# Attention and feed-forward on one core: the q and k parts go from SBUF straight into the stacks

## The chip, the cores and the metric

The kernel runs on one core of a Trainium2 chip. A core has five engines that run side by side, each in the order of its own program: TensorE (PE in the profile), VectorE (DVE), ScalarE (ACT), GpSimd (POOL) and SyncE (SP), which here only issues transfers (DMA). They wait for each other on semaphores. TensorE reads SBUF and writes PSUM; transfers move data between DRAM and SBUF, or within SBUF, on 16 DMA engines. The metric is the device time of one execution in microseconds (us).

## What is computed

Cross-attention with 8 heads over 16 batches, then a feed-forward layer with quantised activations and weights. The part that the change touches:

```python
qh = layernorm(x).reshape(16, 8, 8, 256)      # batch, head, d, l
kh = vh = ctx.reshape(16, 8, 8, 256)
qk = einsum('bhdq,bhdl->bhql', qh, kh) * scale
sm = softmax(qk, axis=-1)
ret = einsum('bhql,bhdl->bhdq', sm, vh)       # back to (16, 64, 256)
x = x + gamma * ret
# then x + ffn(layernorm(x)): gate, up, rms_norm, down, with rounded x and weights
```

## The kernel before

There are 8 tiles (`T`), of 128 rows each: two batches of 64 rows. Row 128 is (batch, head, d), with d (0 to 7) innermost. In a tile there are 16 (batch, head) pairs, `BH`, and TensorE contracts over d only. To use more of its rows, and to keep f32 accuracy with bf16 products, q and k are split into three bf16 parts each (`PARTS`): the first is the rounded value (L623, L625), `rest` is what it leaves (L298), the second is `rest` rounded (L632), the third what that leaves (L307). `k_parts` and `q_parts` hold them with 128 partitions, two tiles deep. A score product needs the 3 x 3 combinations of parts in one contraction: `k_stack` and `q_stack` have 72 partitions of (k part, q part, d) with all 16 heads' rows along the free dimension, and three further partitions for the row maxima; they are three tiles deep (`NBUF`).

The way from parts to stacks leads through DRAM. `store` (L290) writes a part of a tile to `k_scratch` or `q_scratch`, which reorders (head, d) into (d, head); six stores a tile. `load_k` and `load_q` (L320, L328) read them back, each part of k three times over, six loads of 24 partitions a tile. For tile 0 `load_first` (L336) does it in halves.

For each head pair TensorE makes a score product A (L435, two matmuls into `psA`), DVE takes the negative row maximum (L763); half a tile's maxima are split into three bf16 parts on POOL (L962 to L965), turned on TensorE (L481), copied by ACT (`mt`, L644) and sent by SP into the last three partitions of `q_stack` (L379). Fourteen heads later (`LAG`) the B product (L449) makes the transposed scores less the maximum, ACT the exponential (L608), and TensorE the outputs (L465). The feed-forward layer of a tile is interleaved with the heads of the next tiles. In tiles 0 and 1 the three weights are also prepared: absolute sum on ACT (L636), mean on TensorE and DVE (L487, L769), rounding on POOL and DVE (L954, L776), turning on TensorE (L501).

Each engine's program is written out over one counter `m`, two steps a head, 32 a tile; constants such as `SP_STORE` or `ACT_QK1` say at which `m` of a tile a step stands in its engine's program. No engine is paced by `m`: it goes on as soon as its waits are met, but never past a step that still waits. On SP the order in a tile is: first half's maxima (m = 20), six stores (21), second half's maxima (36), six loads (37); on ACT the late loads of `x` and `ctx` for tiles 3 to 7 stand at m = 19 of tile 0, just ahead of the copy of `mt` (20), and the loads of `w_up` and `w_down` at m = -4.

## Time and profile before

| | |
|---|---|
| two runs shown | 227.09 and 233.07 us, median 230.08 |
| profiled execution | 226.87 us, span of its instructions 225.1 |
| busy: PE, DVE, ACT, POOL | 165.9 (74%), 148.6 (66%), 135.0 (60%), 115.4 (51%) |
| chain that ended last | PE 32%, POOL 26%, DVE 12%, issue 10%, DMA 10%, ACT 6% |
| transfers | 19.95 MB in 15707 packets, 15.20 MB read from DRAM, 4.19 MB written |

Busy time is summed over the span. "Issue" is time in which an engine waited for nothing that the profile shows. The chain is followed back from the last instruction, at each step to what released it. The tiles' heads begin at 20.87 us; the last tile ends with a feed-forward layer of its own, from about 203 us, in which little overlaps. In the middle all four computing engines are busy for most of the time.

### The profile page before, as it was taken

What the parts mean: (1) busy time and instruction counts of PE and PEld (TensorE: products, weight loads), DVE (VectorE), ACT (ScalarE), POOL (GpSimd) and SP (SyncE); (2) the same over time, 40 slices, a digit from 0 to 9 for tenths busy, and PEclk for the clock granted to TensorE, in tenths of its full rate; (3) what the DMA queues carried; (4) which work ended last, traced back from release to release, by engine and by line L of the source; (5) the groups of instructions that cost most, each with busy time, mean ns of one, the idle gap of its engine ahead of it and who ended that gap; (6) DMA issues with size and microseconds to landing.
All of it is one profiled execution on the core that took longest, in us unless ns stands there. A gap on an engine that the chain in (4) does not pass through costs nothing.

```text
span 225.1 us, 4319 instructions
## 1 busy us (share of the span) xinstructions
PE 165.9 (74%) x1382; PEld 95.9 (43%) x1382; DVE 148.6 (66%) x284; ACT 135.0 (60%) x274; POOL 115.4 (51%) x290
## 2 busy tenths in 40 slices
PE   0002573389769969898988989889989996973792
PEld 0002261255355534555455555455646643522332
DVE  2301755153937685998898799799899886246282
ACT  3105055273446666868868987886975977871432
POOL 4308632323252163767686677586457438447140
PEclk9999995556679996999999999999999999997589
DMA  6746799705821154116406414431610000000000
GB/s 155 238 102 176 239 244 202 215 1 111 150 55 40 37 149 90 47 49 147 117 5 159 101 48 122 110 83 50 153 37 5 0 28 7 1 22 3 23 0 23
DMA packets 15707, 19.95 MB, mean 89 GB/s; under 512 B 2597, under 2 KB 14005, under 8 KB 14677
## 3 DMA queue, kind: packets, MB, share of 16 engines
q1 hardware_dynamic: 11397, 14.43, 26.3%
q10 hardware_dynamic: 4288, 5.24, 8.8%
q8 instruction: 11, 0.18, 0.3%
q14 instruction: 11, 0.09, 0.1%
HBM read 15.20 MB, written 4.19 MB: 86 GB/s over the span
## 4 chain that ended last, share of the span: by engine, by line
PE 32%; POOL 26%; DVE 12%; issue 10%; DMA 10%; ACT 6%; ACTq 2%; POOLq 0%; DVEq 0%
PE psO L465 6%; PE psA L435 6%; PE psB L449 5%; POOL hw L317 5%; POOL hq L1020 3%; DMA q_stack<-mt 3%; PE psG L538 3%; DMA k_stack<-k_scratch 3%; DMA k_scratch<-k_parts 3%; DVE h L855 2%; PE psG L575 2%; PE psG L501 2%; DVE mneg L763 2%; DVE gu L844 2%; ACT th L679 2%
## 5 line engine op out<-in xcount | busy, mean ns | idle before, releaser
L763 DVE TENSOR_REDUCE mneg<-psA 128x2 f32<-128x512 f32 x128 | 82.2, 678 | 27.2 <-PE psA L435 27.1
L608 ACT ACTIVATE probs<-psB 128x512 f32<-128x512 f32 x128 | 73.3, 596 | 25.2 <-PE psB L449 24.4
L435 PE MATMUL psA<-k_stack,q_stack 72*128 72x256 bf16 x256 | 52.9, 294 | 21.4 <-DMA k_stack<-k_scratch 20.9
L449 PE MATMUL psB<-q_stack,k_stack 75*128 75x256 bf16 x256 | 51.0, 284 | 6.9 <-DMA q_stack<-mt 4.8
L435 PEld LDWEIGHTS psA<-k_stack,q_stack 72*128 72x128 bf16 x256 | 22.6, 103 | 35.8 <-issue 29.1
L465 PE MATMUL psO<-probs,vt 128*32 128x256 f32 x512 | 36.2, 403 | 1.0 <-ACT probs L608 1.0
L449 PEld LDWEIGHTS psB<-q_stack,k_stack 75*128 75x128 bf16 x256 | 23.2, 101 | 20.7 <-DMA q_stack<-mt 5.9
L317 POOL TENSOR_TENSOR hw<-h,lnw 128x512 f32<-128x512 f32 x15 | 19.2, 1278 | 20.6 <-DVE h L855 12.4
L465 PEld LDWEIGHTS psO<-probs,vt 128*32 128x32 f32 x512 | 13.8, 113 | 14.7 <-issue 8.4
L844 DVE SCALAR_TENSOR_TENSOR gu<-th,psG 128x512 f32<-128x512 f32 x15 | 10.3, 688 | 9.7 <-ACT th L679 9.7
L679 ACT ACTIVATE th<-psG,tscale 128x512 f32<-128x512 f32 x15 | 10.3, 688 | 7.6 <-PE psG L538 7.5
L307 POOL TENSOR_TENSOR k_parts<-rest,k_parts 128x256 bf16<-128x256 f32 x7 | 4.7, 669 | 14.5 <-ACT k_parts L632 14.5
L954 POOL TENSOR_SCALAR w_sb<-w_sb,winv 128x2048 f32<-128x2048 f32 x3 | 5.9, 1967 | 11.1 <-DVE winv L772 11.1
L855 DVE TENSOR_TENSOR h<-psU,gu 128x512 f32<-128x512 f32 x15 | 10.4, 691 | 0.5
L863 DVE TENSOR_REDUCE h_max<-hw 128x1 f32<-128x1024 f32 x8 | 9.7, 1211 | 1.4 <-POOL hw L317 1.4
L538 PE MATMUL psG<-wgT,aT 128*128 128x512 bf16 x30 | 9.9, 412 | 0.6 <-ACT aT L670 0.5
L575 PE MATMUL psG<-wdT,hT 128*128 128x256 bf16 x64 | 9.1, 289 | 1.6 <-ACT hT L703 1.2
L703 ACT ACTIVATE hT<-psG 128x1024 bf16<-128x1024 f16 x7 | 7.1, 1019 | 5.1 <-PE psG L554 5.1
L538 PE MATMUL psU<-wgT,aT 128*128 128x512 bf16 x30 | 9.8, 412 | 0.1
L501 PE MATMUL psG<-ident,w_sb 128*128 128x128 f32 x24 | 6.5, 426 | 4.4 <-DVE w_sb L776 4.0
L888 DVE SCALAR_TENSOR_TENSOR y_sb<-psG,yscale,x 128x256 f32<-128x256 f32 x8 | 3.9, 484 | 7.4 <-PE psG L575 7.4
L623 ACT ACTIVATE k_parts<-c_sb 128x256 bf16<-128x256 f32 x7 | 2.9, 420 | 9.5 <-issue 9.5
(134 smaller groups left out, 256.7 us busy)
## 6 DMA issues: line engine op xcount, KB each, us to landing
k_stack<-k_scratch SPq DMA_DIRECT2D x21, 192.0 KB
q_stack<-q_scratch SPq DMA_DIRECT2D x21, 192.0 KB
q_scratch<-q_parts SPq DMA_DIRECT2D x24, 64.0 KB, 2.5
k_scratch<-k_parts SPq DMA_DIRECT2D x21, 64.0 KB, 2.2
w_sb<-in_L_ffn_w_gate_dram ACTq DMA_DIRECT2D x1, 1024.0 KB, 7.6
w_sb<-in_L_ffn_w_up_dram ACTq DMA_DIRECT2D x1, 1024.0 KB, 6.2
w_sb<-in_L_ffn_w_down_dram ACTq DMA_DIRECT2D x1, 1024.0 KB, 16.1
out_dram<-y_sb SPq DMA_DIRECT2D x8, 128.0 KB, 1.9
```

The lines of the kernel that those rows point to most:

```text
L317: eng.tensor_tensor(hw[:, half], h[:, half], lnw[:, half], ALU.mult).then_inc(s_hw, 1)
L435: mm = pe.matmul(psA[n % A_BANKS][:, qt * L:(qt + 1) * L], q_stack[0:STACK, t % NBUF, bh, qt * P:(qt + 1) * P], k_stack[0:STACK, t % NBUF, ...
L449: mm = pe.matmul(psB[b % 2][:, lt * L:(lt + 1) * L], k_stack[:, t % NBUF, bh, lt * P:(lt + 1) * P], q_stack[:, t % NBUF, bh, :], start=Tru ...
L465: mm = pe.matmul(psO[32 * j:32 * (j + 1), half * L:(half + 1) * L], vt[:, t % 2, lt, half * GROUP + j, par, :], probs[:, (GROUP * g + j) % ...
L501: mm = pe.transpose(bank[:, j * P:(j + 1) * P], src, ident[:, :])
L538: mm = pe.matmul(bank[:, :], aT[:, kc, :], wgT[:, w, kc, c * 512:(c + 1) * 512], start=(kc == 0), stop=(kc == KC - 1))
L575: mm = pe.matmul(banks[BANK_DOWN][:, 0:L], hT[:, ic, :], wdT[:, ic, :], start=(ic == 0), stop=(ic == IC - 1))
L608: act.activation(probs[:, b % RING, :], psB[b % 2][:, :], ACT.Exp, scale=SCALE).then_inc(s_exp, 1)
L679: act.activation(th[:, c, :], gate_up(u, c)[0][:, :], ACT.Tanh, scale=tscale[:, 0:1]).then_inc(s_th, 1)
L763: dve.tensor_reduce(mneg[:, k % MBUF, QT * (bh % HALF):QT * (bh % HALF + 1)], psA[n % A_BANKS][:, :].rearrange("p (q l) -> p q l", q=QT), ...
L844: dve.scalar_tensor_tensor(out=gu[:, c, :], in0=th[:, c, :], scalar=1.0, in1=gate_up(u, c)[0][:, :], op0=ALU.add, op1=ALU.mult).then_inc(s ...
L855: dve.tensor_tensor(h[:, c * 512:(c + 1) * 512], gate_up(u, c)[1][:, :], gu[:, c, :], ALU.mult).then_inc(s_h, 1)
```

## The change

The scratch tensors in DRAM go, and with them `store`, `load_k`, `load_q` and `load_first`. The rows of a tile are now loaded as (d, batch and head), d outermost, so that the 16 heads of one d lie in 16 neighbouring partitions; the output is stored in the same order, and the places that turned (head, d) around are adapted: `on`, the source of the `vt` copies, the turning of `on`. `load_part` copies one part of one tile, 128 partitions x 256 (64 KB), from `k_parts` or `q_parts` into 8 partitions of a stack, 16 x 256 each, and does so three times, for the three places of that part: 9 transfers for k and 9 for q. All 18 count on one semaphore per stack buffer, and TensorE waits for all of them before a tile's first score product.

The order changes with it. In a tile SP now has: first half's maxima (m = 20), nine K transfers for the tile after the next (26), second half's maxima (36), nine Q transfers (36). For tile 0 the 18 transfers are shared by SP (12) and ACT (6); tile 1's K goes out on ACT, nine transfers ahead of the first absolute sum; `w_gate` is issued behind ACT's six. The late loads move to SP, one tile each, at m = 21 to 25, and `w_down` to m = 21 on ACT. The statistics of `x` are taken in three groups instead of two. Weight rounding, products, exponentials and the feed-forward layer are as before.

```diff
-SP_STORE, SP_LOAD, SP_OUT = -43, -27, 119
-ACT_W, ACT_LATE = -4, 19
+SP_LOAD_K, SP_LOAD_Q, SP_OUT = -38, -28, 119
+ACT_W = (-4, 21)
+SP_LATE = (21, 22, 23, 24, 25)
...
-POOL_INIT, DVE_STATS = 46, 45
+STATS = {-32: range(1, 2), 0: range(2, 3), 45: range(3, 8)}
...
-    q_scratch = nc.dram_tensor("q_scratch", (T, DH, PARTS, BH, L), BF16, kind="Internal").ap()
-    k_scratch = nc.dram_tensor("k_scratch", (T, DH, PARTS, BH, L), BF16, kind="Internal").ap()
-    x_rows = x.rearrange("(g b) d l -> g (b d) l", g=T)
...
+    x_rows = x.rearrange("(g b) (h d) l -> g d (b h) l", g=T, d=DH)
...
+        def load_part(eng, t, k, c, copies=range(PARTS)):
+
+            eng.wait_ge((s_p1, s_p2, s_p3)[c], 2 * t + k + 1)
+            for r in copies:
+                block = (PARTS * c + r, PARTS * r + c)[k]
+                eng.dma_start((k_stack, q_stack)[k][DH * block:DH * (block + 1), t % NBUF],
+                              (k_parts, q_parts)[k][:, t % 2, c, :]).then_inc(s_stack[t % NBUF], DMA)
...
-                if t:
-                    if t >= NBUF:
-                        sp.wait_ge(s_b, BH * (t - NBUF + 1))
-                    if t == 1:
-                        sp.wait_ge(s_stack[0], 2 * PARTS * DMA)
-                    load_k(sp, t)
-                    load_q(sp, t)
...
+                for k, r in ((0, SP_LOAD_K), (1, SP_LOAD_Q)):
+                    t = tile_at(m, r)
+                    if t:
+                        if t >= NBUF:
+                            sp.wait_ge(s_b, BH * (t - NBUF + 1))
+                        if (t, k) != (1, 0):
+                            for c in range(PARTS):
+                                load_part(sp, t, k, c)
...
+                if m in SP_LATE:
+                    t = EARLY + SP_LATE.index(m)
+                    sp.dma_start(x_sb[:, t, :], x_rows[t]).then_inc(s_x[t], DMA)
+                    sp.dma_start(c_sb[:, t, :], ctx_rows[t]).then_inc(s_c[t], DMA)
...
-                    src = banks[BANK_CTX][:, 0:LT * P].rearrange("p (a b i d) -> p a b i d", a=LT, i=2, d=DH)
+                    src = banks[BANK_CTX][:, 0:LT * P].rearrange("p (a d b i) -> p a b i d", a=LT, i=2, d=DH)
```

How the order of instructions changes is best seen at three places. First ACT's program from its start: the copies of tile 0's parts, the load of `w_gate` and the stores of k. Before:

```order
L582 ACTIVATE k_parts<-c_sb 128x256 [waits ctx_loaded0]
L293 DMA k_scratch<-k_parts 16x8x256 [waits first_part]
L353 DMA w_sb<-in_L_ffn_w_gate_dram 128x8x256
L587 ACTIVATE k_parts<-rest 128x256 [waits first_rest]
L293 DMA k_scratch<-k_parts 16x8x256 [waits second_part]
L591 ACTIVATE q_parts<-xhat 128x256 [waits xhat_made]
```

And now, on ACT, from the load of `w_gate`, which stands behind the four copies and ACT's six q transfers, to the first absolute sum (`unused,wsum<-w_sb`), with tile 1's copies between:

```order
L324 DMA w_sb<-in_L_ffn_w_gate_dram 128x8x256
L579 ACTIVATE k_parts<-c_sb 128x256 [waits ctx_loaded1]
L581 ACTIVATE q_parts<-xhat 128x256 [waits xhat_made]
L586 ACTIVATE k_parts<-rest 128x256 [waits first_rest]
L586 ACTIVATE q_parts<-rest 128x256 [waits first_rest]
L318 DMA k_stack<-k_parts 8x16x256 [waits first_part]
L318 DMA k_stack<-k_parts 8x16x256 x2
L318 DMA k_stack<-k_parts 8x16x256 [waits second_part]
L318 DMA k_stack<-k_parts 8x16x256 x2
L318 DMA k_stack<-k_parts 8x16x256 [waits third_part]
L318 DMA k_stack<-k_parts 8x16x256 x2
L593 ACTIVATE unused,wsum<-w_sb 128x2048 [waits w_loaded0]
```

The load of `w_gate` stood behind ACT's first copy; it now stands behind its six q transfers, and nine K transfers of tile 1 stand between it and the absolute sum that reads it. Before, three stores of k and six half loads of the stack stood on ACT ahead of that sum.

Second, SP's program around the two halves of tile 0's maxima (`q_stack<-mt`). Before:

```order
L379 DMA q_stack<-mt 3x16x128 [waits max_rows_copied]
L293 DMA k_scratch<-k_parts 16x8x256 [waits first_part]
L293 DMA q_scratch<-q_parts 16x8x256 [waits first_part]
L293 DMA k_scratch<-k_parts 16x8x256 [waits second_part]
L293 DMA q_scratch<-q_parts 16x8x256 [waits second_part]
L293 DMA k_scratch<-k_parts 16x8x256 [waits third_part]
L293 DMA q_scratch<-q_parts 16x8x256 [waits third_part]
L379 DMA q_stack<-mt 3x16x128 [waits max_rows_copied]
```

And now, on SP, from the last of five pairs of loads of `x` and `ctx`, which follow the first half's maxima, to the second half's:

```order
L364 DMA x_sb<-in_x_dram 128x1x256
L365 DMA c_sb<-in_ctx_dram 128x1x256
L318 DMA k_stack<-k_parts 8x16x256 [waits first_part]
L318 DMA k_stack<-k_parts 8x16x256 x2
L318 DMA k_stack<-k_parts 8x16x256 [waits second_part]
L318 DMA k_stack<-k_parts 8x16x256 x2
L318 DMA k_stack<-k_parts 8x16x256 [waits third_part]
L318 DMA k_stack<-k_parts 8x16x256 x2
L328 DMA k_stack<-one_rows 3x16x256
L350 DMA q_stack<-mt 3x16x128 [waits max_rows_copied]
```

Between the halves there were six stores; now there are ten loads (five such pairs), nine K transfers and the ones. In later tiles the ten loads and the ones are gone from there, and nine K transfers remain where the six stores were.

Third, SP's program at its start, where tile 0's stack is filled. Before, behind six loads of `x` and `ctx`, it had three stores of q and six half loads of the stack:

```order
L293 DMA q_scratch<-q_parts 16x8x256 [waits first_part]
L293 DMA q_scratch<-q_parts 16x8x256 [waits second_part]
L293 DMA q_scratch<-q_parts 16x8x256 [waits third_part]
L347 DMA q_stack<-q_scratch 24x2048 [waits q_stored0]
L347 DMA q_stack<-q_scratch 24x2048 x5
```

And now, behind one load of `ctx` and one of `x`:

```order
L318 DMA k_stack<-k_parts 8x16x256 [waits first_part]
L318 DMA k_stack<-k_parts 8x16x256 x2
L336 DMA c_sb<-in_ctx_dram 128x1x256
L318 DMA k_stack<-k_parts 8x16x256 [waits second_part]
L318 DMA k_stack<-k_parts 8x16x256 x2
L318 DMA k_stack<-k_parts 8x16x256 [waits third_part]
L318 DMA k_stack<-k_parts 8x16x256 x2
L318 DMA q_stack<-q_parts 8x16x256 [waits third_part]
L318 DMA q_stack<-q_parts 8x16x256 x2
```

A wait for stores to come back from DRAM (`q_stored0`) has gone, and each part is sent as soon as it is made.

## Rows read from the trace of the kernel before

**Rows 1.** Timeline, 0 to 32 us: start, duration, engine, line, [idle before]

```profile
1.63 0.43 SPq L363 DMA_DIRECT2D c_sb<-in_ctx_dram  x1
...
2.89 0.42 ACT L582 ACTIVATE k_parts<-c_sb 128x256 bf16<-128x256 f32 x1 [0.89 <-DMA c_sb<-in_ctx_dram]
...
5.88 0.42 ACT L591 ACTIVATE q_parts<-xhat 128x256 bf16<-128x256 f32 x1 [0.64 <-DVE xhat L739]
...
16.79 0.42 ACT L623 ACTIVATE k_parts<-c_sb 128x256 bf16<-128x256 f32 x1 [9.51 <-issue]
...
19.02 1.89 ACT L636 ACTIVATE unused<-w_sb 128x2048 f32<-128x2048 f32 x1
...
20.87 1.01 PE L435 MATMUL psA<-k_stack,q_stack 72*128 72x256 bf16 x4 [20.87 <-DMA k_stack<-k_scratch]
...
21.68 0.42 PE L487 MATMUL psG<-wsum,ones 128*128 128x1 f32 x2
...
22.70 0.15 DVE L769 TENSOR_SCALAR wmean<-psG 128x1 f32<-128x1 f32 x1
```

**Rows 2.** Chain of waits in order of time: start, duration, what

```profile
34.98 7.80 DMA q_stack<-mt
...
123.07 0.44 ACT vt L720 x2
```

**Rows 3.** Timeline of 32 to 75 us

```profile
33.11 1.53 ACTq L616 DMA_DIRECT2D c_sb<-in_ctx_dram  x1
...
34.69 0.27 ACT L644 ACTIVATE mt<-psU 48x128 bf16<-48x128 bf16 x1 [1.39 <-issue]
...
34.86 1.90 ACT L636 ACTIVATE unused<-w_sb 128x2048 f32<-128x2048 f32 x1
...
42.83 0.61 PE L449 MATMUL psB<-q_stack,k_stack 75*128 75x256 bf16 x2 [4.83 <-DMA q_stack<-mt]
...
45.68 1.90 ACT L636 ACTIVATE unused<-w_sb 128x2048 f32<-128x2048 f32 x1
...
56.34 0.38 PE L449 MATMUL psB<-q_stack,k_stack 75*128 75x256 bf16 x2
...
64.15 0.66 PE L501 MATMUL psU<-ident,w_sb 128*128 128x128 f32 x4 [1.73 <-ACT vt L720]
```

**Rows 4.** Timeline of 120 to 140 us: SP's queue and PE

```profile
128.55 0.38 PE L449 MATMUL psB<-q_stack,k_stack 75*128 75x256 bf16 x2
...
134.59 0.78 SPq L379 DMA_DIRECT2D q_stack<-mt  x1
...
137.76 0.38 PE L449 MATMUL psB<-q_stack,k_stack 75*128 75x256 bf16 x2
```

**Rows 5.** Instructions that touch `q_scratch`: ns, min/median/max

```profile
L293 SPq DMA_DIRECT2D q_scratch<-q_parts x24: 536/597/1148, 6.3 to 148.0; - x24
```

**Rows 6.** Transfers of 171-174 us, tenths of 16 engines, 40 slices

```profile
DMA  0000000000000000000000022100000007000000
```

**Rows 7.** Queues of 0-4, 26-36, 143-153, 171-174 us: packets, MB, share

```profile
q1 hardware_dynamic: 580, 0.53, 47.5%
q10 hardware_dynamic: 893, 1.62, 58.9%
q1 hardware_dynamic: 1097, 0.72, 28.2%
q1 hardware_dynamic: 51, 0.01, 1.8%
```

**Rows 8.** Page, part 6: KB each, us from issue to landing

```profile
w_sb<-in_L_ffn_w_gate_dram ACTq DMA_DIRECT2D x1, 1024.0 KB, 7.6
w_sb<-in_L_ffn_w_down_dram ACTq DMA_DIRECT2D x1, 1024.0 KB, 16.1
```

**Rows 9.** Timeline of SP's queue: two merged issues of `mt`

```profile
171.28 9.08 SPq L379 DMA_DIRECT2D q_stack<-mt  x2
```

**Rows 10.** Page, part 2: TensorE's granted clock, tenths, 40 slices

```profile
PEclk9999995556679996999999999999999999997589
```

More of the change, by code:

```diff
@@ L195, in build @@
         banks = (psG, psU)
-        s_x = [sem(f"x_loaded{i}") for i in range(EARLY + 1)]
-        s_c = [sem(f"ctx_loaded{i}") for i in range(EARLY + 1)]
+        s_x = [sem(f"x_loaded{i}") for i in range(T)]
+        s_c = [sem(f"ctx_loaded{i}") for i in range(T)]
         s_w = [sem(f"w_loaded{i}") for i in range(3)]
@@ L288, in w_copied @@
             return (s_wTd, on_dve) if k in WB_ON_DVE else (s_wT, k + 1 - on_dve)
-        def store(eng, t, k, c):
-            src, dst, done = ((k_parts, k_scratch, s_kst[c]), (q_parts, q_scratch, s_qst))[k]
-            eng.dma_start(dst[t, :, c].rearrange("d b l -> b d l"), src[:, t % 2, c, :]).then_inc(done[t % 2], DMA)
         def first_rest(eng, t, k):
@@ L361, in _ @@
         def _(sp):
-            for t in range(EARLY):
-                sp.dma_start(c_sb[:, t, :], ctx_rows[t]).then_inc(s_c[t], DMA)
-                sp.dma_start(x_sb[:, t, :], x_rows[t]).then_inc(s_x[t], DMA)
-            for c in range(PARTS):
-                sp.wait_ge((s_p1, s_p2, s_p3)[c], 2)
-                store(sp, 0, 1, c)
-            sp.wait_ge(s_qst[0], PARTS * DMA)
-            load_first(sp, 1, 0)
-            load_first(sp, 1, 1)
+            sp.dma_start(c_sb[:, 0, :], ctx_rows[0]).then_inc(s_c[0], DMA)
+            sp.dma_start(x_sb[:, 1, :], x_rows[1]).then_inc(s_x[1], DMA)
+            load_part(sp, 0, 0, 0)
+            sp.dma_start(c_sb[:, 1, :], ctx_rows[1]).then_inc(s_c[1], DMA)
+            load_part(sp, 0, 0, 1)
+            load_part(sp, 0, 0, 2)
+            load_part(sp, 0, 1, 2)
+            sp.dma_start(x_sb[:, 2, :], x_rows[2]).then_inc(s_x[2], DMA)
+            sp.dma_start(c_sb[:, 2, :], ctx_rows[2]).then_inc(s_c[2], DMA)
             sp.wait_ge(s_rows, 1)
@@ L427, in _ @@
                     t, i, bh = unit(n)
-                    if n == 0:
-                        pe.wait_ge(s_first, 2 * PARTS * DMA)
-                    elif i == (0 if t else HALF):
-                        pe.wait_ge(s_stack[t % NBUF], 2 * PARTS * DMA * (t // NBUF + 1))
+                    if i == 0:
+                        stack_loaded(pe, t)
                     if n >= A_BANKS:
@@ L472, in _ @@
                     take(BANK_CTX, s_vt, 2 * (t + 1))
-                    pe.wait_ge(s_c[min(t, EARLY)], DMA)
+                    pe.wait_ge(s_c[t], DMA)
                     for lt in range(LT):
@@ L632, in _ @@
                         act.activation((k_parts, q_parts)[k][:, t % 2, 1, :], rest[:, k, :], ACT.Copy).then_inc(s_p2, 1)
+                    if t == 1:
+                        for c in range(PARTS):
+                            load_part(act, t, 0, c)
                 if m in ACT_WS:
@@ L746, in _ @@
                 n, after = divmod(m, 2)
-                if m in (2 * FIRST, DVE_STATS):
-                    tiles = range(1, EARLY) if m == 2 * FIRST else range(EARLY, T)
-                    for t in range(tiles[0], min(tiles[-1], EARLY) + 1):
+                if m in STATS:
+                    tiles = STATS[m]
+                    for t in tiles:
                         dve.wait_ge(s_x[t], DMA)
```

98 lines of the change are left out of this document (25 added, 73 removed).

## The prediction

> **What bounds the kernel now.** I read the chain of waits first, then the timeline of its two long pieces, then one steady tile, then the transfers. The chain holds only two long transfer waits. The first is the start: TensorE's first score product stands still until 20.87 us, until `k_stack` has come back from DRAM [rows 1]. The second is a single transfer of 12 KB, the row maxima `mt` into `q_stack`, which is given 7.80 us of the chain at 34.98 [rows 2] because the late loads of `x` and `ctx`, five tiles of 128 KB each, were issued just ahead of it [rows 3]. From tile 2 on no transfer is on the chain; the reader is to see there that the maxima's second half is issued at 134.59 and its first reader, a B product, starts at 137.76 [rows 4], so transfers have a few microseconds to spare. What the change can give therefore lies in tiles 0 and 1; what it can take lies in every tile.
>
> **The unit price.** Each of the 18 transfers of a tile moves 64 KB into 8 partitions. Issue: the stores of before take the same 64 KB from the same tiles and cost SP 0.60 us (median 597 ns) [rows 5]; the transfer of `mt`, SBUF to SBUF into 3 partitions, costs 0.78 [rows 4]. Packets: 51 of `mt` (256 B) cost 0.018 x 16 x 3.0 / 51 = 17 ns; 1097 of the store stretch (mostly 512 B to DRAM) 0.282 x 16 x 10 / 1097 = 41 ns; 580 of the first loads (mostly 1 KB) 52 ns; the weights 0.589 x 16 x 10 / 1.62 MB = 58 ns a KB [rows 7]. The new packets are 512 B, SBUF to SBUF: twice 17 is 34 ns, which I take, between 17 and 41. With 16 packets on each of 8 engines one transfer drains in 0.54 us (0.27 to 0.66), just under its issue.
>
> The Trainium skill, "DMA: Bandwidth & Descriptors", section on why a DMA increments its semaphore by 16, says that the slowest dimension of both sides decides how many engines serve a transfer, the largest number up to 16 dividing both. It gives 3 for `mt`, and the trace agrees with its digit of 2; it gives 8 for the new transfers and for the `x`, `ctx` and output transfers with their new (d, head) order. It speaks against the change: with 16 engines the sum below would come out at 220.8 (nothing given back behind the B products, no longer last store), with 8 at 222.0.
>
> **Start.** Removed: six stores and the six half loads behind them. `k_parts` is made at 3.31 [rows 1]; SP then issues 12 transfers and one load, 12 x 0.60 + 0.43 = 7.6, until 11.0. The drain of all 18 and three loads on the same 8 engines is 18 x 0.54 + 3 x 16 x 0.052 = 12.3, from about 4.9 to 17.2. Either is ahead of 20.87, so the first products stop being last. But the next of that stretch is late: the absolute sum of `w_gate`, at 19.02 [rows 1], which everything up to the maxima waits for. ACT now does, after its query part at 6.30, six transfers and one copy (3.6 + 0.4), and only then issues `w_gate`, at 10.3. It lands 7.6 later [rows 8] at 17.9, or, behind all of the above, 64 x 58 ns = 3.7 later than 17.2, at 20.9. ACT itself makes tile 1's parts (16.79 to 19.02, 2.2 us), then issues nine transfers (5.4): 10.3 + 0.8 (the dearest issue in these rows, for 1 MB) + 2.2 + 5.4 = 18.7. I take the middle, 19.8, which is 0.8 late. Against it, the two score reductions that stood between the sum and the mean are done early: the sum's product ended at 22.10 and the mean began at 22.70, 0.6 saved. Net **+0.2**: scores that begin almost 4 us earlier are worth nothing.
>
> **The wait of 7.80 us.** The late loads leave ACT (1.53 us of issue for L616, with ACT's copy of `mt` then 1.39 behind nothing else) [rows 3]: I take 1.0 of the 1.39, so `mt` is issued at 34.98 + 0.2 - 1.0 = 34.2 with idle engines. Alone it takes 1.75 (171.28, last packets by 173.03) [rows 6, 9], with its semaphore 2.0: there at 36.2. What ends last then is ACT: it issues `w_down` (0.6) and does the absolute sum of `w_up`, which began at 34.86 [rows 3], at 34.7 (34.86 + 0.2 - 1.0 + 0.6). It ends at 36.6; a mean's product and one score pair later, for which I take 1.1, the B products start at 37.7 instead of 42.83: **-5.1**.
>
> **What is late next.** SP issues ten loads of 128 KB right behind `mt`, then nine K transfers and the ones, then the second half of `mt`, all in one queue. On the 8 engines, from 36.4: loads 10 x 16 x 52 ns = 8.3, `w_down` 16 x 4 x 58 ns = 3.7, K 4.9, ones 0.5, less 1.0 for `w_down`'s head start: 52.8, and the second half is there at 53.5. Its reader stood at 56.34, 13.5 behind the first B product [rows 2, 3]; at 37.7 + 13.5 = 51.2 it would be asked for. So 2.3 of the 5.1 are given back there: -2.8. In that stall DVE and POOL go on with what followed it in before (POOL's and DVE's steps to tile 1's `vt`, for which TensorE waits until 64.15, 7.8 later [rows 3]), so part returns. Bound above: nothing is recovered beyond the -5.1. Bound below: `w_down`, issued at 34.5 and there 7.6 later at 42.1, holds the third absolute sum, which stood at 45.68; the 18.5 from there to 64.15 then end at 60.6, **-3.6**. Between the two I take -4.3. Part of tile 0 ran at half clock: the granted clock falls to half in slices 7 to 9 (33.8 to 50.6) [rows 10], behind and through TensorE's standing idle. With the idle of 4.83 us ahead of 42.83 gone I expect 1.0 more; with a new idle before 53.5 not all of it.
>
> **Steady tiles.** SP issues 18 transfers instead of 6 stores and 6 loads: 10.8 us. Cover: the K transfers start when the last B product of the old tile ends, 128.93, and nine end at 134.33; the maxima follow at 134.59 [rows 4]. Nothing lost, with 0.26 us of margin. Strided access, in the two ACT copies into `vt` (0.44 together [rows 2]) and the normalisation, moves the same elements: I take 0; if it doubled, 0.44 a tile, 3 us in seven tiles, which the range holds. The last store on 8 engines takes 8 more packets of 52 ns: **+0.4**.
>
> Sum against the profiled execution (226.87; span 225.1, 1.77 around it): -4.3 - 1.0 + 0.4 = -4.9, **222.0 us**. The two runs shown are 227.09 and 233.07; the profiled one stands by the faster, and their median, 230.08, is 1.4% above it.
>
> **The rivals.**
> *The loads collide less* (26%): if transfers spread over 16 engines or new packets cost 17 ns, the second half of `mt` is there before 51.2, the -5.1 stays, and if TensorE set the pace from 42.83 to the end of the half clock at 50.6 [rows 10], half of these 7.8 us comes back: 226.87 - 5.1 - 3.9 + 0.4 = 218.3. For it: `mt` itself had 17 ns. Against: the ten loads are DRAM reads at 52 ns whatever the new packets cost.
> *The wait only moves* (18%): if the ten loads are served ahead of `w_down`, it lands 8 us later, the third sum returns to 45.68 or beyond, and the second half of `mt` to 56: 226.87 + 0.4 = 227.3. For it: `w_down` took 16.1 in before under such loads [rows 8]. The start alone giving nothing is already in the sum.
> *Slower: the maxima queue behind K in every tile* (12%). Place: SP, between 128.93 and 134.59. The reader at 137.76 less 2.0 needs the issue by 135.76, so nine transfers may take 6.8 us, 0.76 each. Each 0.1 beyond, by issue or by drain (16 packets), costs 0.9 a tile in six tiles, 5.4 us. It decides from 0.85, where it has eaten the 4.9 of the sum; at 0.95 the time is 222.0 + 10.5 = 232.5. For it: `mt`'s own issue is 0.78, and 52 ns a packet would be 0.83. Against: 0.60 and 41 ns for the same 64 KB in the stores.
>
> **How the numbers follow.** My forecast has 44% (219.5 to 224.5), the better case 26% (214.5 to 219.5), the moved wait 18% (224.5 to 229), the slow one 12% (above). The range 214.5 to 229 leaves out the slow case and a little below. Two per cent of 226.87 is 4.5 us, about what a measurement of this kernel can tell from no change; 222.3 divides my forecast. Faster: 0.26 + 0.6 x 0.44 = 0.52; slower, above 231.4, most of the last case: 0.11; within: 0.37.
>
> **What would show it.** First scores near 17 us, but the absolute sum of `w_gate` still at 19 to 21; the first B product near 37.7; a TensorE idle of some 2 us before the ninth B product, ended by `mt`; transfer share at about half of 16 engines under the new transfers; issue of each near 0.60; the distance from one first half of `mt` to the next unchanged in later tiles. The forecast is wrong if the nine K issues take over 6.8 us, if the ninth B product stands over 5 us, or if `w_gate` lands after 22.

## The result and the profile after

The change makes the kernel slower: a median of 259.82 us (253.3 to 265.62, 11 runs) against 231.13 for the kernel before (10 runs) on the same chip, a ratio of 1.1264 with a 95% interval of 1.111 to 1.1418. The profiled execution takes 254.85 us with a span of 253.0, that is 27.9 more than the 225.1 before. The forecast was 222.0, and its range ended at 229. Ratios, here and below, compare the faster executions of both kernels, medians take all of them, and the profiles of e7_clear, e9_abs, e10_k1_late and e12_quiet are of slower ones.

The page of the kernel after: busy time by engine, the transfers' bytes per slice, the queues (packets, MB, share of 16 engines), bytes of DRAM, the chain's shares by engine, two groups (busy us, mean ns | idle before and what ended it), and one transfer (KB, us to landing).

```profile
PE 173.2 (68%) x1382; PEld 99.2 (39%) x1382; DVE 149.3 (59%) x284; ACT 136.7 (54%) x274; POOL 116.4 (46%) x294
...
q1 hardware_dynamic: 21929, 12.27, 31.2%
...
HBM read 5.77 MB, written 1.05 MB: 27 GB/s over the span
...
PE 35%; DMA 26%; SPq 11%; POOL 9%; DVE 7%; issue 6%; ACT 3%; ACTq 1%; POOLq 0%; DVEq 0%
...
L402 PE MATMUL psA<-k_stack,q_stack 72*128 72x256 bf16 x256 | 55.5, 306 | 30.7 <-DMA q_stack<-q_parts 29.7
L416 PE MATMUL psB<-q_stack,k_stack 75*128 75x256 bf16 x256 | 52.8, 292 | 17.1 <-DMA q_stack<-mt 15.1
...
w_sb<-in_L_ffn_w_gate_dram ACTq DMA_DIRECT2D x1, 1024.0 KB, 18.0
```

The computing engines are about as busy as before; what grew is waiting. Reads from DRAM fell from 15.20 to 5.77 MB and writes from 4.19 to 1.05, and yet transfers hold 26% of the chain instead of 10%, and SP's queue, which was nowhere among its leaders, 11%. TensorE waits 15.1 us for the maxima ahead of B products (`L416`) and 29.7 for the first stack. Both are waits for transfers within SBUF.

The chain of waits of the kernel after, in order of time (start, duration, what), where [rows 2] had one long wait for `mt`:

```profile
10.96 18.02 DMA w_sb<-in_L_ffn_w_gate_dram
...
31.03 16.51 DMA w_sb<-in_L_ffn_w_up_dram
...
86.26 6.25 DMA q_stack<-mt
...
108.74 6.25 DMA q_stack<-mt
...
132.69 6.35 DMA q_stack<-mt
...
156.66 3.99 DMA q_stack<-mt
...
175.59 6.00 DMA q_stack<-mt
```

The old wait of 7.80 at the start is gone from the chain, as the change meant it to be. In its place stand two landings, `w_gate` with 18 us and, issued behind its absolute sum, `w_up` with 16.5 (6.2 in the kernel before); then a wait of some 6 us for the maxima in one tile after another. The absolute sum of `w_up` begins at 47.56, TensorE stands 3.70 us for it, and the first B product comes at 50.77 instead of 42.83. The timeline of the kernel after (start, duration, engine, line) shows the start and a later tile:

```profile
14.38 14.43 ACTq L318 DMA_DIRECT2D k_stack<-k_parts  x9
...
17.73 5.36 SPq L328 DMA_DIRECT2D k_stack<-one_rows  x2
...
29.00 1.91 ACT L593 ACTIVATE unused<-w_sb 128x2048 f32<-128x2048 f32 x1 [14.21 <-DMA w_sb<-in_L_ffn_w_gate_dram]
...
29.70 1.01 PE L402 MATMUL psA<-k_stack,q_stack 72*128 72x256 bf16 x4 [29.70 <-DMA q_stack<-q_parts]
...
31.32 0.43 DVE L709 BATCH_NORM_STATS2 stats<-x_sb 128x6 f32<-128x256 f32 x1 [22.45 <-DMA x_sb<-in_x_dram]
...
44.95 0.78 SPq L350 DMA_DIRECT2D q_stack<-mt  x1
...
80.29 5.91 SPq L318 DMA_DIRECT2D k_stack<-k_parts  x9
...
86.26 0.77 SPq L350 DMA_DIRECT2D q_stack<-mt  x1
...
92.56 0.61 PE L416 MATMUL psB<-q_stack,k_stack 75*128 75x256 bf16 x2 [4.07 <-DMA q_stack<-mt]
```

At the start two rows show issues that are held up, which I read as full queues: nine issues take ACT 14.43 us, 1.60 each, and two small transfers take SP 5.36; in the later tile an issue takes 0.655 (5.91 for nine at 80.29). The first scores come at 29.70, not 20.87. VectorE, which reduces them to maxima, stands until 31.32 for `x` of tile 2, whose statistics come first in its order. The first maxima are issued at 44.95, not 34.98. In the steady tile the nine K transfers leave SP on time, in 5.91 us, and the maxima are issued right behind them; only their landing is late, 6.3 us after their issue, and the B product stands for 4.07. Around their wait the transfers look like this (10 us from 80; digits in tenths of 16 engines, 40 slices, then the queue; then one microsecond of it in the windows view: us, busy time and count of each engine, the granted clock, the DMA share and GB/s):

```profile
DMA  0000002824535655666556665766566656665566
...
q1 hardware_dynamic: 1181, 0.57, 49.4%
...
88.00:89.00 1.00, 0.47 (x3) 0.11 (x2) 0.96 (x4) 0.76 (x2) 0.37 (x1) 1.00 0.63 62
```

From 83 us on the digits stay at 5 to 7, and yet only 61 or 62 GB/s pass in each microsecond from 84 to 91 (59 over the 10 us, whose first 1.5 are empty). At 61 GB/s one transfer of 64 KB takes **1.07 us**, 16 packets of **67 ns** on each of eight engines. The queue's row gives the same as a mean, 0.494 x 16 x 10 us / 1181 = 67 ns. The share of 0.63 is more than eight engines' worth, but in the trace 8 to 14 packets are under way at any instant from 84 to 90 us and never fewer than eight, which fits eight engines that never rest. The stall costs the clock too. In the windows view the 8 us from 90 read:

```profile
90.00:98.00 8.00, 5.44 (x37) 3.00 (x38) 2.26 (x5) 3.34 (x9) 4.12 (x14) 0.57 0.63 70
```

TensorE stood until 92.56, and the clock granted in this stretch is 0.57, just above the lower of its two levels (1.2 GHz), against 1.00 in the 10 us before it.

The 27.9 us add up by the issues of the first half of `mt`. The start costs 44.95 - 34.98 = 10.0. From there to tile 1 the kernel after gets 1.2 back (33.1 us against 34.3). From the first half of tile 1's maxima (78.06 against 69.26) to that of tile 6's (188.23 against 161.70) it takes 110.2 instead of 92.4: **17.7** in five tiles, 3.7 to 5.2 in four of them and 0.2 in one, where the maxima landed in 3.99 us; why was not followed up. Nor was the end, which costs 1.4.

### The profile page after: what moved, and what is told of

Same layout as the page of the kernel before. It is cut to its first block, busy times and chain, and to the rows that moved or that the text cites. A ratio compares the mean times of both kernels' runs of the same rounds, so it can differ in the third digit from the quotient of the medians.

```text
span 253.0 us, 4359 instructions
## 1 busy us (share of the span) xinstructions
PE 173.2 (68%) x1382; PEld 99.2 (39%) x1382; DVE 149.3 (59%) x284; ACT 136.7 (54%) x274; POOL 116.4 (46%) x294
## 3 DMA queue, kind: packets, MB, share of 16 engines
q1 hardware_dynamic: 21929, 12.27, 31.2%
HBM read 5.77 MB, written 1.05 MB: 27 GB/s over the span
## 4 chain that ended last, share of the span: by engine, by line
PE 35%; DMA 26%; SPq 11%; POOL 9%; DVE 7%; issue 6%; ACT 3%; ACTq 1%; POOLq 0%; DVEq 0%
DMA q_stack<-mt 11%; SPq L318 11%; PE psO L432 8%; DMA w_sb<-in_L_ffn_w_gate_dram 7%; DMA w_sb<-in_L_ffn_w_up_dram 7%; PE psB L416 7%; PE psA L402 6%; PE psG L542 4%; PE psG L505 2%; PE psU L505 2%; POOL hw L306 2%; ACTq L318 1%; POOL hq L976 1%; DMA x_sb<-in_x_dram 1%; PE psU L442 1%
## 5 line engine op out<-in xcount | busy, mean ns | idle before, releaser
L720 DVE TENSOR_REDUCE mneg<-psA 128x2 f32<-128x512 f32 x128 | 81.9, 677 | 27.2 <-PE psA L402 27.2
L402 PE MATMUL psA<-k_stack,q_stack 72*128 72x256 bf16 x256 | 55.5, 306 | 30.7 <-DMA q_stack<-q_parts 29.7
L416 PE MATMUL psB<-q_stack,k_stack 75*128 75x256 bf16 x256 | 52.8, 292 | 17.1 <-DMA q_stack<-mt 15.1
L402 PEld LDWEIGHTS psA<-k_stack,q_stack 72*128 72x128 bf16 x256 | 23.9, 108 | 46.0 <-issue 37.9
L432 PE MATMUL psO<-probs,vt 128*32 128x256 f32 x512 | 38.6, 424 | 1.0 <-ACT probs L568 1.0
L416 PEld LDWEIGHTS psB<-q_stack,k_stack 75*128 75x128 bf16 x256 | 23.8, 103 | 31.2 <-DMA q_stack<-mt 17.6
L709 DVE BATCH_NORM_STATS2 stats<-x_sb 128x6 f32<-128x256 f32 x7 | 2.6, 417 | 22.5 <-DMA x_sb<-in_x_dram 22.5
L593 ACT ACTIVATE unused<-w_sb 128x2048 f32<-128x2048 f32 x3 | 5.7, 1907 | 16.8 <-DMA w_sb<-in_L_ffn_w_gate_dram 14.2
L542 PE MATMUL psG<-wdT,hT 128*128 128x256 bf16 x64 | 11.3, 335 | 1.6 <-ACT hT L660 1.2
L874 POOL TENSOR_SCALAR rstd<-mv 128x1 f32<-128x1 f32 (+1 forms) x3 | 0.6, 195 | 25.0 <-DVE mv L712 25.0
## 6 DMA issues: line engine op xcount, KB each, us to landing
w_sb<-in_L_ffn_w_up_dram ACTq DMA_DIRECT2D x1, 1024.0 KB, 16.5
```

The costliest lines, as they stand in the source:

```text
L402: mm = pe.matmul(psA[n % A_BANKS][:, qt * L:(qt + 1) * L], q_stack[0:STACK, t % NBUF, bh, qt * P:(qt + 1) * P], k_stack[0:STACK, t % NBUF, ...
L416: mm = pe.matmul(psB[b % 2][:, lt * L:(lt + 1) * L], k_stack[:, t % NBUF, bh, lt * P:(lt + 1) * P], q_stack[:, t % NBUF, bh, :], start=Tru ...
L432: mm = pe.matmul(psO[32 * j:32 * (j + 1), half * L:(half + 1) * L], vt[:, t % 2, lt, half * GROUP + j, par, :], probs[:, (GROUP * g + j) % ...
L542: mm = pe.matmul(banks[BANK_DOWN][:, 0:L], hT[:, ic, :], wdT[:, ic, :], start=(ic == 0), stop=(ic == IC - 1))
L720: dve.tensor_reduce(mneg[:, k % MBUF, QT * (bh % HALF):QT * (bh % HALF + 1)], psA[n % A_BANKS][:, :].rearrange("p (q l) -> p q l", q=QT), ...
```

## Experiments

The theory after the result (A): eight destination partitions side by side share too narrow a way into SBUF, so that the eight engines hold each other up. The rivals: the transfers are slow by their number (18 issues, 128 packets each), or it is not their drain at all but SP's order.

**e1_spread: the same transfers, the eight rows 9 partitions apart.** Both stacks get the same new order of rows, so each product adds up the same terms.

```diff
-    eng.dma_start((k_stack, q_stack)[k][DH * block:DH * (block + 1), t % NBUF],
+    eng.dma_start((k_stack, q_stack)[k][block:STACK:PARTS * PARTS, t % NBUF],
```

> The kernel after the change, with one line altered: the rows of both stacks are numbered d * 9 + block instead of block * 8 + d, so that the 8 destination partitions of a transfer lie 9 apart instead of side by side. Same transfers, same 8 destination partitions each, same packets. In the changed kernel nine K transfers are issued in 5.9 us but the 12 KB of maxima behind them land 6.3 us after their issue, so a transfer drains in about 1.07 us. Theory A (side-by-side partitions share a narrow way into SBUF): the drain falls to 0.65 us or less, the wait for the second half of the maxima behind K goes from about 6.3 to 2 us, the first score product comes at 18 to 20 us instead of 29.7, and the time falls from 255 to 225 to 232 us. Theory B (8 engines at about 67 ns a packet, wherever it lands): nothing changes, drain 1.07, time 253 to 257.

Measured: 230.91 us median (10 runs), ratio to the kernel before 0.9956 (0.9889 to 1.0023), span of the profiled execution 225.8. Its page, the same queue:

```profile
q1 hardware_dynamic: 21929, 12.27, 20.2%
```

The same 21929 packets and 12.27 MB took 31.2% of 253.0 us before the edit, 57.6 ns a packet on the whole program's mean, and take 20.2% of 225.8 now, 33.3. In the steady stretch from 80 to 90 us it is 29 ns (0.235 x 16 x 10 / 1289) instead of 67. Its timeline:

```profile
14.31 0.68 SPq L340 DMA_DIRECT2D x_sb<-in_x_dram  x1
...
21.78 1.01 PE L402 MATMUL psA<-k_stack,q_stack 72*128 72x256 bf16 x4 [21.78 <-DMA q_stack<-q_parts]
...
36.07 0.38 ACTq L324 DMA_DIRECT2D w_sb<-in_L_ffn_w_down_dram  x1
36.36 0.77 SPq L350 DMA_DIRECT2D q_stack<-mt  x1
...
41.64 0.61 PE L416 MATMUL psB<-q_stack,k_stack 75*128 75x256 bf16 x2 [2.00 <-DMA q_stack<-mt]
...
78.42 0.75 SPq L350 DMA_DIRECT2D q_stack<-mt  x1
...
80.85 0.39 PE L416 MATMUL psB<-q_stack,k_stack 75*128 75x256 bf16 x2 [0.64 <-DMA q_stack<-mt]
```

The 6 us waits are gone: maxima issued at 78.42 are read at 80.85. Number and size of the transfers, their issue and their order are untouched, so their place in SBUF alone made 27.2 us of span (253.0 to 225.8), start included. But the gain that I had forecast is not there either: the first B product comes at 41.64, 1.2 ahead of the 42.83 before [rows 3], not 5.

**e2_half and e3_third: fewer bytes, or fewer transfers, from tile 3 on.** e2_half copies only the first half of each row there, e3_third only the first of three copies, so both leave the rest of those stacks stale.

```diff
-    eng.dma_start((k_stack, q_stack)[k][DH * block:DH * (block + 1), t % NBUF],
-                  (k_parts, q_parts)[k][:, t % 2, c, :]).then_inc(s_stack[t % NBUF], DMA)
+    n = L if t < NBUF else L // 2
+    eng.dma_start((k_stack, q_stack)[k][DH * block:DH * (block + 1), t % NBUF, :, 0:n],
+                  (k_parts, q_parts)[k][:, t % 2, c, 0:n]).then_inc(s_stack[t % NBUF], DMA)
```

```diff
-    for r in copies:
+    for r in (copies if t < NBUF else copies[0:1]):
```

> From tile 3 on each of the 18 transfers moves only the first half of each row: 256 B packets instead of 512, as many packets on as many engines (the second half of the rows is left as the buffer's earlier tile had it). Theory A, bytes into neighbouring partitions are what counts: the drain of one transfer halves, from 1.07 to about 0.55 us, which is under its issue of 0.655; the wait behind K falls to about 2 us, and tiles 3 to 7 take 18.7 to 19.5 us each instead of 21 to 24. Theory B, a fixed cost for each packet: drain stays near 1.0, tiles stay at 21 to 24 us. The start, tiles 0 to 2, is unchanged under both.

> From tile 3 on only the first of the three copies of each part is transferred: 6 transfers a tile instead of 18 (the other two thirds of the stack rows are left as an earlier tile had them). This takes away two thirds of the drain and leaves everything else of the change. If the drain of the stack transfers is the whole of the loss in later tiles, these tiles return to the 18.7 us of the kernel before and the B products no longer wait for the maxima; about 12 us are gained from tile 3 on, 240 to 244 us in all. If something else in later tiles (strided copies into vt, the output on 8 engines, the new waits) costs time, they stay above 19.5 us.

Measured, one run each: 239.99 and 242.25 us. In both, first halves of the maxima then follow each other by 18.7 us, as in the kernel before (117.65 to 136.38 in e2_half, 120.26 to 138.98 in e3_third), while the start stays as late as after the change (45.51 and 44.85). So the loss in later tiles is the drain's whole, and it goes by bytes: e2_half has all 18 issues and all 128 packets of each. Half the bytes at one transfer per 0.655 us ask for 50 GB/s, less than the 61 that pass side by side; all of them ask for 100.

**e4_k_behind: the maxima ahead of K.** K of the next tile is issued behind the second half of the maxima, in front of q.

```diff
-SP_LOAD_K, SP_LOAD_Q, SP_OUT = -38, -28, 119
+SP_LOAD_K, SP_LOAD_Q, SP_OUT = -28, -28, 119
```

> The nine K transfers of a tile stand behind the second half of the maxima instead of ahead of it (SP_LOAD_K -28 instead of -38), just ahead of the nine Q transfers. Nothing is left out. If only the place in the queue matters, the maxima land 2 us after their issue and the tiles return to about 18.7 us: 238 to 244 us. If the drain is the bound, 18 transfers of 1.07 us are 19.3 us and more than a tile of 18.7: the first half of the maxima or the stack itself comes late instead, and the time stays at 248 to 256.

Measured: 296.99 us, ratio 1.2876 (1.2746 to 1.3006), worse than any theory expected. From its chain of waits:

```profile
130.57 9.44 DMA q_stack<-mt
...
160.78 10.22 DMA q_stack<-mt
```

The wait was not removed but given to the other half: the first half of the next maxima now stands behind 18 transfers in one row and lands 9 to 10 us after its issue, in a tile of about 30 us. Whatever stands first on SP, one tile's stack has 18 x 1.07 = 19.3 us to drain, longer than a tile of 18.7.

**e5_step3, e8_step8, e11_step2: how far apart is enough.** The rows of a transfer lie 3, 8 or 2 partitions apart, so within 22, 57 or 15 partitions (in the last two, the ninth block lies side by side).

```diff
# e5_step3
-    block = (PARTS * c + r, PARTS * r + c)[k]
-    eng.dma_start((k_stack, q_stack)[k][DH * block:DH * (block + 1), t % NBUF],
+    a, b = ((c, r), (r, c))[k]
+    eng.dma_start((k_stack, q_stack)[k][REP * a + b:REP * (a + 1):PARTS, t % NBUF],
# e8_step8
+    rows = slice(block, STACK - DH, DH) if block < DH else slice(STACK - DH, STACK)
+    eng.dma_start((k_stack, q_stack)[k][rows, t % NBUF],
# e11_step2
+    pair, odd = divmod(block, 2)
+    first = 2 * DH * pair + odd
+    rows = slice(first, first + 2 * DH - 1, 2) if block < DH else slice(STACK - DH, STACK)
+    eng.dma_start((k_stack, q_stack)[k][rows, t % NBUF],
```

> The change's kernel with one line edited: the eight rows of a transfer lie 3 partitions apart (rows 24a + 3d + b) instead of side by side. With rows side by side a packet of the drain took 67 ns (0.494 of 16 engines over 10 us for 1,181 packets), with rows 9 apart 29 ns. Theory A (each group of four neighbouring partitions has one way in, so what counts is how many of the eight rows fall into one group: four side by side, one at 9 apart, two at 3 apart): 67 / 2 = about 34 ns a packet, 16 packets = 0.54 us a transfer, less than the 0.655 us of its issue, so the drain is hidden and the time is that of the kernel with rows 9 apart, 230 to 233 us. Rival (distance itself counts, the spread over 24 partitions lies between 8 and 64): about 50 ns, 0.8 us a transfer, nine K transfers end 1.3 us later than their issue, maxima behind them wait in every tile, 238 to 244 us.

> The change's kernel with the rows of eight of the nine blocks 8 partitions apart (rows block + 8d); the ninth block lies side by side in rows 64 to 71. Theory A as for 3 apart, with nothing shared between groups: eight rows in eight groups of four, 29 ns a packet for eight blocks, 67 for the ninth, about 33 on the mean. Theory B (rows 32 partitions apart also share a way, so rows 0 and 32, 8 and 40, ... meet): two rows to a way as at 3 apart, 34 ns, with the ninth about 38 on the mean. Either way below the issue of 0.655 us but for the last block's 1.07 us: 231 to 235 us. By the Trainium skill, SBUF - State Buffer, section Door 1: The DMA port swizzle, partitions 32 apart do share a port, and a port carries 27.2 GB/s, which would make an estimate of 38 ns for two 512 B rows at a time.

> The change's kernel with the eight rows of a transfer 2 partitions apart (rows 16 times the pair of blocks + odd + 2d; the ninth block side by side in rows 64 to 71), so that each of four neighbouring groups of four partitions takes two of the eight rows. At 3 and at 8 apart a packet took 28 to 29 ns, as at 9 apart, with 34 expected; side by side (four rows to a group) 67. Theory A (a group of four passes some 30.6 GB/s, which is 4 x 512 B in 67 ns, so two rows to a group need 33 ns): about 33 ns where the eight engines are full, at the start, some 120 GB/s there instead of 150 to 165, first scores 1 to 2 us later than the 21.8 of rows 9 apart; later tiles hidden behind the issue: 228 to 233 us. Rival B (two rows to a group cost nothing): 28 to 29 ns and 150 to 165 GB/s at the start, 226 to 231 us. Rival C (what counts is the stretch of partitions, 16 here against 24 and 64): 45 ns or more, 235 to 245 us.

Measured, one run each: 226.49, 227.34 and 225.96 us. The queue of each from 80 to 90 us, in this order:

```profile
q1 hardware_dynamic: 1275, 0.60, 22.8%
```

```profile
q1 hardware_dynamic: 1335, 0.62, 23.7%
```

```profile
q1 hardware_dynamic: 1138, 0.54, 20.3%
```

That is 28.6, 28.4 and 28.5 ns a packet, the same as at 9 apart. At the crowded start, between 13 and 20 us, all queues together moved 210, 204 and 209 GB/s, against 221 at 9 apart and 128 side by side, and the first scores came at 22.64, 23.14 and 21.69, against 21.78 and 29.70. The rival that mere distance counts is out: a stretch of 15 partitions is about as good as one of 64. My own 33 to 38 ns for two rows in a group of four missed as well, but they asked the wrong question. One transfer per 0.655 us wants 100 GB/s; over the two groups that eight rows side by side touch that is 50 each, over the four groups of e11_step2 25 each. The rate that passed side by side, 61 GB/s over two groups, is 30.6 for one. A group with 25 to carry need not slow down. This fits all five arrangements (and e2_half, with 25 for each of two groups), but the size of a group is argued from the fit, not shown. The Trainium skill, "SBUF — State Buffer", section "Door 1: The DMA port swizzle", says that four neighbouring partitions share one of 16 ports and that a transfer into partitions 0 to 3 reached 27.6 GB/s; eight side by side are two ports there, an estimate of 55 GB/s from that page, and the 61 measured here are a tenth above it. The same section puts partitions 32 apart on one port; e8_step8, which has such rows, shows no cost of it, but with four ports left to it need not.

**e6_first and e7_clear: why e1_spread doesn't win at the start.** In e1_spread VectorE's first maxima wait for `x` of tile 2, which stands last in SP's row (14.31), and stack 0 lands 7 us behind its last issue. e6_first puts `w_gate` and `x` of tile 2 in front of all stack transfers; e7_clear also moves the late loads ahead of the maxima.

```diff
+    sp.dma_start(x_sb[:, 2, :], x_rows[2]).then_inc(s_x[2], DMA)      # behind x_sb[:, 1, :], instead of behind the stack
+    load_w(act, 0)                                                    # behind x_sb[:, 0, :], instead of behind load_part(act, 0, 1, 1)
-ACT_W = (-4, 21)                     # e7_clear alone
-SP_LATE = (21, 22, 23, 24, 25)
+ACT_W = (-4, 8)
+SP_LATE = (8, 9, 10, 11, 12)
```

> The kernel with rows 9 apart (e1_spread), and two loads moved to the front: w_gate right behind x of tile 0 on ScalarE's queue instead of behind its six transfers of q, x of tile 2 right behind x of tile 1 on SP instead of behind the stack's twelve. In e1_spread the first scores came at 21.78 us though the last transfer of stack 0 was issued by 14.3, the DMA share in between was about 0.55 (eight of 16 engines full), and VectorE's first maxima waited for x of tile 2 until 22.73. Theory: the removal of the DRAM round trip bought nothing at the start because these 24 transfers of 64 KB stand on eight engines together with w_gate, and x of tile 2 stands last; with the two loads in the empty first 8 us the first scores come at 16 to 18 us, the first B at 36 to 38, the span falls by 4 to 5 us: 225 to 228 us, ratio to before 0.975 to 0.985. Rival: w_gate in front holds up x and c of tile 0, first scores at 20 us or later: 230 to 234 us.

> e6_first with the late loads issued earlier in the order: w_down at step 8 instead of 21 on ScalarE, x and c of tiles 3 to 7 at steps 8 to 12 instead of 21 to 25 on SP, so that they stand ahead of the first maxima (step 20) and not with them. In e1_spread these maxima took 5.24 us to land beside w_down and the late loads, against 2.4 us in a quiet stretch. Theory: another 2 to 3 us less than e6_first, 222 to 226 us, ratio to before 0.965 to 0.975. Rival: 2.3 MB more ahead of the maxima push back w_up or K of tile 1, and nothing is won: as e6_first.

Measured: e6_first 1.0151 of the kernel before (1.01 to 1.0201), e7_clear 0.9934 (0.9869 to 0.9999). Neither theory's gain came. In e7_clear `w_down`, issued at 25.73, landed only 14.8 us later, and the maxima went out before that: issued at 37.87, they were read at 43.30, again 5.4 us later. The timeline of e6_first:

```profile
14.07 7.65 ACTq L318 DMA_DIRECT2D k_stack<-k_parts  x9
...
19.61 1.01 PE L402 MATMUL psA<-k_stack,q_stack 72*128 72x256 bf16 x4 [19.61 <-DMA q_stack<-q_parts]
...
21.77 1.91 ACT L593 ACTIVATE unused<-w_sb 128x2048 f32<-128x2048 f32 x1 [7.29 <-issue]
...
23.82 0.58 PE L454 MATMUL psG<-wsum,ones 128*128 128x1 f32 x2 [3.20 <-ACT unused L593]
```

Scores come 2.2 us earlier than in e1_spread, but ACT, busy with nine issues that take 7.65 us, starts the absolute sum of `w_gate` only at 21.77, 7.29 us idle, and TensorE waits 3.20 for it at 23.82. The transfers had not been the only ones late: their issue blocks the engine that issues them. What e6_first loses later, 2.6 us by the second half of tile 2's maxima, was not followed up.

**e9_abs and e10_k1_late: the two causes taken away.** Both stand on e6_first. e9_abs sets the absolute sum ahead of the nine issues; e10_k1_late also moves these nine behind the landing of stack 0.

```diff
-ACT_WS, PE_W, DVE_W, POOL_WQ, DVE_WQ = (-8, 22, 34), (3, 26, 38), (3, 26, 38), (4, 27, 39), (8, 32, 44)
+ACT_WS, PE_W, DVE_W, POOL_WQ, DVE_WQ = (-10, 22, 34), (3, 26, 38), (3, 26, 38), (4, 27, 39), (8, 32, 44)
# e10_k1_late alone: from behind tile 1's parts to behind load_w(act, 1), which waits for stack 0
-                    if t == 1:
-                        for c in range(PARTS):
-                            load_part(act, t, 0, c)
+                    if k == 1:
+                        for c in range(PARTS):
+                            load_part(act, 1, 0, c)
```

> e6_first with one number changed: ScalarE's pass over w_gate stands at step -10 instead of -8, ahead of the nine K transfers of tile 1 that ScalarE issues. In e6_first w_gate had landed by 10.2 us and the first scores came at 19.61, but ScalarE was busy with those nine issues until 21.72 (7.65 us of it held back by the full queue), so the pass began at 21.77 and TensorE, which waits for its sums after two units, stood from 20.6 to 23.82; the first maxima came at 35.74. Theory: with the pass at 14 us this wait is gone, the first maxima are issued at 31.5 to 32.5, the time falls by 3 to 4 us to 224 to 228 (ratio to before 0.975 to 0.985). Rival: another wait follows at once (tile 1's K, w_up, the late loads that collide with the maxima), and the first B stays at 40 us or later: 229 to 233 us.

> e9_abs with ScalarE's nine K transfers of tile 1 moved behind the wait for stack 0 and the issue of w_up. In e1_spread and e6_first, from the end of w_gate to the first scores, the DMA share stood near 0.55 at 130 to 160 GB/s: eight of 16 engines full. Theory (stack 0's last parts, issued by 14.5 us, share these eight engines with tile 1's K): the first scores come at 17 to 18 us instead of 19.6, and with e9_abs's order the first maxima at 29.5 to 31; time 222 to 226 us, ratio 0.965 to 0.98. Rival (stack 0 is late by the queue's own row, K of tile 1 in the other queue takes nothing from it): first scores at 19 to 20 us, and K of tile 1 late for step 32: as e9_abs or 1 to 2 us worse.

Measured: 223.9 us (ratio 0.985, 0.9716 to 0.9984) and 224.44 (0.983, 0.9694 to 0.9966). Both lie far below the kernel after and 1.5 to 1.7% below the kernel before, with intervals that only just leave out no change; between them there is nothing to tell. The timeline of e9_abs has the first scores at

```profile
20.39 1.01 PE L402 MATMUL psA<-k_stack,q_stack 72*128 72x256 bf16 x4 [20.39 <-DMA q_stack<-q_parts]
```

and that of e10_k1_late reads:

```profile
18.80 1.01 PE L402 MATMUL psA<-k_stack,q_stack 72*128 72x256 bf16 x4 [18.80 <-DMA q_stack<-q_parts]
...
32.31 0.38 ACTq L324 DMA_DIRECT2D w_sb<-in_L_ffn_w_down_dram  x1
32.60 0.77 SPq L350 DMA_DIRECT2D q_stack<-mt  x1
...
37.95 0.61 PE L416 MATMUL psB<-q_stack,k_stack 75*128 75x256 bf16 x2 [2.06 <-DMA q_stack<-mt]
```

The two profiles run alike until the last transfer of stack 0 has been issued, at 13.7 us in both, so K of tile 1, in ACT's queue, very likely took the 1.6 us from stack 0 in SP's; it is one profile each. The Trainium skill, "DMA: Bandwidth & Descriptors", section "Issuing engines are not separate DMA queues", says that transfers of all issuing engines interleave on the same 16 engines, and the 1.6 us agree with it. The first maxima are issued at 34.12 in e9_abs and 32.60 in e10_k1_late, against 35.74 in e6_first; each is 1.6 us later than the latest that was expected. The first B product of e10_k1_late, at 37.95, is 4.9 us earlier than before the change. The 5.3 us that the maxima take to land are left: `w_down` was issued 0.29 us ahead of them.

**e12_quiet: the late loads behind the maxima.**

```diff
-ACT_W = (-4, 21)
-SP_LATE = (21, 22, 23, 24, 25)
+ACT_W = (-4, 24)
+SP_LATE = (37, 38, 39, 40, 41)
```

> e10_k1_late with the late loads behind the maxima instead of beside them: w_down at step 24 instead of 21, x and c of tiles 3 to 7 at steps 37 to 41 instead of 21 to 25. In e10_k1_late w_down was issued at 32.31 us, 0.29 ahead of the first maxima, which took 5.30 us to land. Theory (the maxima stand behind w_down's packets on the same engines): they land in 2.2 to 3 us, the first B comes 2 to 3 us earlier, at 35 to 36 us, and the time falls by 1 to 3 us to 221 to 223 (ratio 0.965 to 0.98). Rival: the late loads are only late elsewhere (x of tiles 3 to 7 for the statistics of step 45, w_down for ScalarE's pass of step 34) and nothing is won: 223 to 226 us.

Measured: 237.71 us (4 runs, median, 233.7 to 239.68), against 230.75 for the kernel before. Its timeline, once more:

```profile
36.48 0.77 SPq L350 DMA_DIRECT2D q_stack<-mt  x1
...
39.29 0.63 PE L416 MATMUL psB<-q_stack,k_stack 75*128 75x256 bf16 x2
...
66.89 1.73 DVE L709 BATCH_NORM_STATS2 stats<-x_sb 128x6 f32<-128x256 f32 x5 [11.23 <-DMA x_sb<-in_x_dram]
```

The maxima, issued at 36.48, were read at 39.29: 2.8 us instead of 5.3, as the theory had it. The first B product still came 1.3 us later than in e10_k1_late and not 2 to 3 earlier, as the maxima were issued 3.9 later: this execution's first scores came at 22.76 instead of 18.80, though the two programs are the same up to there. One execution's start can differ from another's by that much. And the rival took more than the 2.5 us back: `x` of tiles 3 to 7 stood behind nine q transfers in SP's row, and VectorE waited 11.23 us for it.

## Why the prediction was wrong

**The unit price** is the step that failed, in its second half. Issue was taken as 0.60 us and measured 0.655. One engine per destination partition, eight of 16, held as far as the rows show: digits of 5 to 7 and never fewer than eight packets under way. But the drain was put at 0.54 us, 16 packets of twice `mt`'s 17 ns, with 41 ns as its upper bound; it was 67 ns on the mean and 1.07 us. All rows that I priced it by were of transfers that don't ask eight neighbouring partitions to take 64 KB: the 17 ns were 3 rows of 4 KB, the 41 ns went to DRAM, the 52 and 58 ns into all 128 partitions. I bounded the packet by its size and by its kind and never by where it lands, though the change had altered just that: before, `k_stack` and `q_stack` were filled by blocks of 24 neighbouring rows at a time, after it by 8. e1_spread shows that with this one thing mended the price is near the forecast, 29 ns against 34.

**Steady tiles** were right in their mechanism and wrong in their term. The place (maxima behind nine K transfers on SP), the margin and the slope were those of the slower rival, which held 12%: by its own working, 0.31 us beyond 0.76 cost 0.9 x 3.1 = 2.8 us a tile, 16.7 in six. Measured were 17.7 in five. I had left the margin to issue, where it held (5.91 us for nine, with 6.8 allowed), and thought of the drain as the smaller of the two.

**Start.** "First scores near 17 us" came at 29.70. With 1.07 in the place of 0.54 the prediction's sum gives 4.9 + 18 x 1.07 + 2.5 = 26.7. The other 3 us fit what it left out of that drain, K of tile 1 and `w_gate` under way at the same time; how much each took in this kernel was not measured. e1_spread, with the cheap drain, still has 21.78, and e10_k1_late, with `w_gate` ahead of the stack and K of tile 1 behind it, 18.80. That scores are not the last thing there was right. But the absolute sum of `w_gate` began at 29.00, as its landing, at 28.98, passed the limit of "after 22" that the prediction had named for itself. And the prediction had no late landing of two other loads that came behind it: `x` of tile 2, for which VectorE stood until 31.32, and `w_up`, issued behind that sum and landed at 47.54, so that the sum of `w_up` began at 47.56 and not at 34.7.

**The wait of 7.80 us** left the chain, and the -5.1 did not come: the first B product came at 50.77 and not at 37.7. In the kernel after the wait is buried under the late sum of `w_up`; in e1_spread, where it could show, the maxima still took 5.3 us. The step had them issued among idle engines, but the change itself sends `w_down` 0.29 us ahead of them. e12_quiet moves `w_down` and the ten loads behind them away and has the maxima read in 2.8; it does not tell the two apart. In the kernel before, too, the loads of `x` and `ctx` were not alone ahead of the maxima: `w_down` was issued at 23.23 and landed 16.1 us later [rows 8], at 39.3, while they waited.

```profile
23.23 0.60 ACTq L353 DMA_DIRECT2D w_sb<-in_L_ffn_w_down_dram  x1
```

The -5 is to be had (4.9 at the first B product in e10_k1_late), but by three further moves, and of it 1.5 to 1.7% remain in the time. The 1.0 us that the prediction put on the clock was not measured by itself: the granted clock of tile 0 did rise, from 0.50 between 42 and 52 us before to 1.00 between 43 and 62 after.

**What is late next**, loads and nine K transfers ahead of the second half of `mt`, was priced at a stand of 2.3 us. In the kernel after TensorE stood 0.34 us for it, at 65.05, and in e10_k1_late, where the first B product came when the prediction wanted it, not at all. **The tail** was put at +0.4 and cost 1.4.

Of the sum's miss of 32.9 us (222.0 to 254.85) later tiles make 17.7, the start 14.1 (8.8 lost where 5.3 were to be won) and the end 1.0.

## What to carry to other kernels

Price a transfer by where it lands as well as by its bytes, packets and issue: count the destination partitions, ask how near they stand to each other, and take the rate from a row that fills a like stretch. If the trace has none, that is the widest bound of all, and the range must hold it. When a copy into few partitions is slow, spreading its rows in the tile is one line; and a queue's row is read by its landing, since issues can run on time while what follows them stands.
